# Mixing after the product with W: x transposed on VectorE, rows evicted and mixed per half

## The diff under test

The product with W is taken on unmixed x. A second load of x brings it with the depth in four groups of partitions (`x_re`), VectorE transposes it in 32x32 blocks (`transpose_x`), ScalarE takes the high part and GpSimd the low part (VectorE for tiles 0, 2 and 3). The order of W's depth is changed to match. Each half of the product, u, is evicted whole by ScalarE (`move_u`) and then mixed by one plain fp32 product with the mixing matrix as weights (`mix`); `tail` adds to that bank as before. Mixing matrices, router softmax and low-rank branch are done for pairs of tiles. The loads of W come first, and the order of the start is new: the first products stand ahead of the mixing matrices. PSUM is shared out anew: two banks for u, four for mixed first halves, one for mixed second halves.

```diff
 @block.sync
-            sp.dma_start(cond_sb[:], cond).then_inc(ld_cond, 16)
-            sp.dma_start(W0_sb[:], W0).then_inc(ld_w0, 16)
...
+            def load_r(t):
+                wait_past(sp, xT_ok, t - RBUFS + 1)
+                for q in range(DC):
+                    sp.dma_start(x_re[q * CH:(q + 1) * CH, t % RBUFS], x_q[t, q]).then_inc(ld_r[t % RBUFS], 16)
+            load_wb(0)
+            sp.dma_start(cond_sb[:], cond).then_inc(ld_cond, 16)
+            load_wb(1)
+            load_r(0)
+            sp.dma_start(W0_sb[:], W0).then_inc(ld_w0, 16)
...
 @block.gpsimd
+            def low_x(t):
+                pool.wait_ge(xT_h_ok, t + 1)
+                pool.tensor_tensor(xT_l[:, t % TBUFS], xT[:, t % 2], xT_h[:, t % TBUFS].bitcast(F32),
+                                   ALU.subtract).then_inc(xT_lp_ok, 1)
...
+            for p in range(2, PAIRS):
+                pool.wait_ge(brow_ok, p - 1)
+                mixing_matrices(p)
+                if p < PAIRS - 1:
+                    low_x(2 * p + 2)
+                    low_x(2 * p + 3)
...
+                bias_rows_of(p - 1)
 @block.tensor
-                for k in range(DC):
-                    last = pe.matmul(yT_bank(g, j)[:, k * P:(k + 1) * P], x_sb[:, j, k * P:(k + 1) * P], moving,
-                                     start=True, stop=True)
+                    for n, (a, w) in enumerate(((xT_h, WT_h), (xT_h, WT_l), (xT_l, WT_h))):
+                        last = pe.matmul(u_ps_of(t, h), a[:, t % TBUFS, c, :], w[:, c, h, 0:COLS[h]],
+                                         start=(c == 0 and n == 0), stop=(c == DC - 1 and n == 2))
+            def mix(t, h, bank):
+                pe.wait_ge(u_ok, 2 * t + h + 1)
+                pe.wait_ge(ablk_ok, t // 2 + 1)
+                return pe.matmul(banks[:, bank, 0:COLS[h]],
+                                 ablk[:, t // 2 % ABUFS, t % 2].rearrange("p s o -> p (s o)"),
+                                 u[:, t % UBUFS, h, 0:COLS[h]], start=True, stop=True)
...
+            transposes_w(3)
+            product(0, 0)
...
+            for p in range(2, PAIRS - 1):
+                product(2 * p, 0)
+                core_pair(p - 2)
+                mix_first(2 * p - 2)
+                mix_first(2 * p - 1)
+                product(2 * p, 1)
+                mix_second(2 * p - 4)
+                tail(2 * p - 4)
+                product(2 * p + 1, 0)
+                mix_second(2 * p - 3)
+                tail(2 * p - 3)
+                product(2 * p + 1, 1)
+                z_transposes(p - 1)
...
+            product(31, 1)
+            core_pair(14)
+            mix_second(28)
+            mix_second(29)
+            tail(28)
+            tail(29)
+            z_transposes(15)
+            mix_second(31)
+            mix_second(30)
+            core_pair(15)
+            tail(30)
+            tail(31)
 @block.scalar
-                act.activation(yT_h[:, j % YBUFS].rearrange("p c t -> p (c t)"), yT_bank(g, j),
-                               ACT.Copy).then_inc(yT_h_ok, 1)
+            def high_x(t):
+                act.wait_ge(xT_ok, t + 1)
+                wait_past(act, u_ps, 2 * (t - TBUFS) + 2)
+                act.activation(xT_h[:, t % TBUFS], xT[:, t % 2], ACT.Copy).then_inc(xT_h_ok, 1)
+            def move_u(t, h):
+                act.wait_ge(u_ps, 2 * t + h + 1)
+                wait_past(act, tail_ps, t - UBUFS + 1)
+                act.activation(u[:, t % UBUFS, h, 0:COLS[h]], u_ps_of(t, h), ACT.Copy).then_inc(u_ok, 1)
 @block.vector
-                low(yT_l[:, j % YBUFS].rearrange("p c t -> p (c t)"), yT_bank(g, j),
-                    yT_h[:, j % YBUFS].rearrange("p c t -> p (c t)")).then_inc(yT_l_ok, 1)
+            def transpose_x(t):
+                dve.wait_ge(ld_r[t % RBUFS], 16 * DC * (t // RBUFS + 1))
+                if t >= 2:
+                    dve.wait_ge(xT_h_ok, t - 1)
+                    wait_low_x(dve, t - 2)
+                dve.transpose(xT[:, t % 2].rearrange("p c (s i) -> p c s i", s=SPT),
+                              x_re[:, t % RBUFS].rearrange("p s (d c) -> p c s d", c=DC)).then_inc(xT_ok, 1)
...
+            for p in range(2, PAIRS - 1):
+                low_mT(p - 2)
+                small_columns(p - 1)
+                transpose_x(2 * p + 3)
+                final(2 * p - 4)
+                routed(p - 1)
+                final(2 * p - 3)
+                low_zT(p - 1)
+                if 2 * p + 4 < TILES:
+                    transpose_x(2 * p + 4)
```

More of the change, by code:

```diff
@@ L12 @@
 P = 128
-GROUP = 8
-WARM = {"start": 9, "condT": 3, "h1": 2, "h2": 4, "att": 2, "ablk": 3, "y0": 4}
+WARM = {"start": 12, "condT": 2, "h1": 2}
 def adaln_ffn(nc, x, cond, W0, b0, W1, b1, W2, b2, weight, bias_k, W_base, b_base, A_w, B_w,
@@ L25, in adaln_ffn @@
     TILES = BATCH * CH // P
[L26 removed]
+    PAIRS = TILES // 2
+    LAST = TILES - 1
     DC = D // P
     OH = O // 2
+    OB = O // P
     SM = R + E
@@ L34, in adaln_ffn @@
     SK = SPT * KC
-    ABUFS = 4
[L36 to L44, removed]
+    assert E * R == P and O == DC * P and D % P == 0 and KO % P == 0 and TILES % 8 == 0 and BATCH == P
+    assert DC == SPT and CH == 32
+    HIGH, MIDDLE, LOW, BIAS = 0, 32, 64, 96
+    NBIAS = 5
+    XBUFS = 8
+    OBUFS = 8
+    RBUFS = 8
+    TBUFS = 4
+    UBUFS = 6
+    ABUFS = 4
+    x_t = x.rearrange("(t s) c d -> t (s c) d", s=SPT)
+    out_t = out.rearrange("(t s) c d -> t (s c) d", s=SPT)
+    x_q = x.rearrange("(t s) i (q e) -> t q i s e", s=SPT, q=DC)
     with ExitStack() as ctx:
@@ new lines, in adaln_ffn @@
+        x_sb = sb("x_sb", [P, XBUFS, D])
+        xT = sb("xT", [P, 2, DC, P])
+        xT_h = sb("xT_h", [P, TBUFS, DC, P], F32R)
+        xT_l = sb("xT_l", [P, TBUFS, DC, P], F32R)
+        u = sb("u", [P, UBUFS, 2, COLS[0]])
+        small = sb("small", [P, 2, SM])
+        nmax = sb("nmax", [P, 2])
+        eprob = sb("eprob", [P, 2, E])
+        esum = sb("esum", [P, 2])
+        rinv = sb("rinv", [P, 2])
+        prob = sb("prob", [P, 2, E])
+        z = sb("z", [P, 2, E, R])
+        zT_h = sb("zT_h", [P, 2 * P], F32R)
@@ L139, in adaln_ffn @@
[L139 to L170, removed]
+        R1, U0 = 4, 5
+        w_banks = [banks[:, c] for c in range(OB)]
+        arT = banks[:, R1, 0:DC * SM]
+        kwrep_ps = banks[:, R1, 0:KO]
@@ new lines, in adaln_ffn, with u_bank, r1_bank @@
+        attcol_ps = banks[:, R1, 0:TILES * KC]
+        bwT = banks[0:2 * R, 3]
+        wsumT = banks[0:OB, 2, 0:P]
+        attm_ps = pz[0:SK, 0:TILES]
+        aggb_col_ps = pz[:, P:P + TILES]
+        aggb_row_ps = pz[0:TILES, 2 * P:3 * P]
+        wsum_bc = pz[:, 3 * P:3 * P + SM]
+        zT_ps_t = pz[:, 0:2 * P]
+        mT_ps_t = pz[0:BIAS, 2 * P:4 * P]
+        def u_bank(t, h):
+            return h if t == 1 else U0 + h
+        def r1_bank(t):
+            return {29: U0, 31: U0 + 1}.get(t, R1)
@@ L205, in adaln_ffn, with wait_low_x @@
         core_h_ok, core_l_ok = sem("core_h_ok"), sem("core_l_ok")
[L207 to L211, removed]
+        xT_ok, xT_h_ok, xT_ld_ok, xT_lp_ok = sem("xT_ok"), sem("xT_h_ok"), sem("xT_ld_ok"), sem("xT_lp_ok")
+        u_ps, u_ok, mix_ps = sem("u_ps"), sem("u_ok"), sem("mix_ps")
+        small_ok, nmax_ok, eprob_ok, rinv_ok, prob_ok, z_ok = (
+            sem("small_ok"), sem("nmax_ok"), sem("eprob_ok"), sem("rinv_ok"), sem("prob_ok"), sem("z_ok"))
         zT_ps, zT_h_ok, zT_l_ok = sem("zT_ps"), sem("zT_h_ok"), sem("zT_l_ok")
-        mT_ps, mT_h_ok, mT_l_ok = sem("mT_ps"), sem("mT_h_ok"), sem("mT_l_ok")
-        brow_ok = sem("brow_ok")
+        mT_ps, mT_h_ok, mT_l_ok, brow_ok = sem("mT_ps"), sem("mT_h_ok"), sem("mT_l_ok"), sem("brow_ok")
         tail_ps, final_ok = sem("tail_ps"), sem("final_ok")
         block = ctx.enter_context(nc.Block())
-        def tile_of(g, j):
-            return g * GROUP + j
         def wait_past(eng, semaphore, n):
-            if not (isinstance(n, int) and n <= 0):
+            if n > 0:
                 eng.wait_ge(semaphore, n)
[L230 to L257, removed]
+        LOW_ON_DVE = (0, 2, 3)
+        def wait_low_x(eng, t):
+            if t in LOW_ON_DVE:
+                eng.wait_ge(xT_ld_ok, 2 * LOW_ON_DVE.index(t) + 2)
+            elif t == 1:
+                eng.wait_ge(xT_lp_ok, 1)
+            elif t >= 4:
+                eng.wait_ge(xT_lp_ok, t - 2)
         @block.sync
@@ L294, in _ @@
                              wsum_hl[:, part, :].bitcast(F32)).then_inc(tail_rows, 16)
[L295 to L300, removed]
+            for t in range(6, RBUFS):
+                load_r(t)
+            for t in range(2, XBUFS):
+                load_x(t)
+            for t in range(RBUFS, RBUFS + 3):
+                load_r(t)
+            for t in range(TILES):
+                if t == LAST:
@@ L316, in _ @@
-            run(sp, step)
-            for j in range(GROUP):
-                sp.wait_ge(stored[j], 16 * (GROUPS + (1 if j == GROUP - 1 else 0)))
```

(285 more changed lines are left out.)

509 lines of the change are left out of this document (189 added, 320 removed).

## What the kernel has to compute

```python
h = gelu(cond @ W0 + b0); h = gelu(h @ W1 + b1)
att = softmax(h @ W2 + b2)                                  # [128, 8]
agg_w = einsum('bk,koi->boi', att, weight[..., 0])          # 32x32 per batch element
y = einsum('boi,bih->boh', agg_w, x) + (att @ bias_k)[:, :, None]
result = einsum('bsd,od->bso', y, W_base) + b_base          # 512 -> 512
ax = einsum('bsd,rd->bsr', y, A_w)                          # 16 columns
probs = softmax(einsum('bsd,ed->bse', y, router_w))         # 8 columns
mixed = einsum('bseq,bse->bsq', einsum('bsr,erq->bseq', ax, cores), probs)
return x + result + einsum('bsr,or->bso', mixed, B_w) * 2.0
```

## The kernel as it stood

| what | value |
|---|---|
| time, median of 3 (lowest, highest) | 161.84 us (161.81, 161.86) |
| profiled execution: its time, its span | 161.78 us, 159.8 us |
| PE (TensorE) busy | 152.0 us, 95% |
| DVE (VectorE), ACT (ScalarE), POOL (GpSimd) busy | 93.8, 52.2, 78.3 us |
| PE share of the chain that ended last | 87% |
| PE busy in tenths, 40 slices of 4 us | 6999999999999999999999999999999999999961 |
| DMA | 18.48 MB in 11,599 packets, mean 116 GB/s |

### One profiled run, no edit

The page is one execution under the profiler, slowest core; times in us unless marked ns, Lnnn a source line. Parts: engine busy times, 40 slices in busy tenths (PEclk is TensorE's granted clock), DMA queues, the critical chain, the costliest instruction groups (busy, mean ns, idle before and its releaser), DMA issues.

```text
span 159.8 us, 3579 instructions
## 1 busy us (share of the span) xinstructions
PE 152.0 (95%) x1227; PEld 148.6 (93%) x1227; DVE 93.8 (59%) x260; ACT 52.2 (33%) x155; POOL 78.3 (49%) x190
## 2 busy tenths in 40 slices
PE   6999999999999999999999999999999999999961
PEld 6778889999999999999999999999999999999950
DVE  2587375656574746555565748474655556474653
ACT  1657653141333333242314233332324131423210
POOL 7958888887556363636455654636363500010000
PEclk9999999999999999999999999999999999999998
DMA  3880332432416070705234251605261523030033
GB/s 58 270 289 0 80 100 104 140 128 91 174 66 201 4 259 4 236 27 185 82 93 173 88 178 47 217 4 198 67 211 56 189 74 135 2 120 11 1 135 131
DMA packets 11599, 18.48 MB, mean 116 GB/s; under 512 B 2179, under 2 KB 2947, under 8 KB 11582
## 3 DMA queue, kind: packets, MB, share of 16 engines
q1 hardware_dynamic: 10812, 18.12, 34.1%
q0 software_dynamic: 192, 0.13, 0.4%
q10 hardware_dynamic: 578, 0.01, 0.2%
HBM read 9.80 MB, written 8.39 MB: 114 GB/s over the span
## 4 chain that ended last, share of the span: by engine, by line
PE 87%; DVE 6%; ACT 2%; issue 2%; DVEq 0%; POOL 0%; POOLq 0%; ACTq 0%
PE pm L444 36%; PE pq L444 19%; PE px L424 17%; PE pm L472 3%; PE pz L454 2%; PE pq L480 2%; PE pq L472 1%; PE pz L459 1%; DVE WT_l L725 1%; PE pz L460 1%; PE px L444 1%; DVE yT_l L725 1%; ACT L658 1%; DVE out_sb L784 1%; PE pq L424 1%
## 5 line engine op out<-in xcount | busy, mean ns | idle before, releaser
L444 PE MATMUL pm<-WT_h,yT_h 128*128 128x256 f32 (+1 forms) x172 | 52.9, 307 | 0.3 <-DVE yT_l L725 0.3
L444 PE MATMUL pm<-WT_h,yT_l 128*128 128x256 f32 (+1 forms) x172 | 49.2, 286 | 0.0
L444 PE MATMUL pm<-WT_l,yT_h 128*128 128x256 f32 (+1 forms) x172 | 49.2, 286 | 0.0
L444 PEld LDWEIGHTS pm<-WT_h,yT_h 128*128 128x128 f32 x172 | 32.5, 189 | 0.5 <-issue 0.5
L424 PE MATMUL px<-ablk,x_sb 128*128 128x128 f32 x248 | 32.7, 275 | 0.1
L444 PEld LDWEIGHTS pm<-WT_l,yT_h 128*128 128x128 f32 x172 | 32.5, 189 | 0.0
L444 PEld LDWEIGHTS pm<-WT_h,yT_l 128*128 128x128 f32 x172 | 32.4, 188 | 0.0
L424 PEld LDWEIGHTS px<-ablk,x_sb 128*128 128x128 f32 x248 | 30.4, 191 | 0.3 <-DVE WT_l L725 0.3
L616 ACT ACTIVATE eprob<-small,nmax 128x8 f32<-128x8 f32 x32 | 9.6, 301 | 55.3 <-DVE nmax L740 55.3
L370 POOL TENSOR_TENSOR ablk<-term,bmask 128x128 f32<-128x128 f32 x31 | 12.4, 401 | 30.2 <-PE px L424 29.4
L444 PE MATMUL pq<-WT_h,yT_h 128*128 128x280 f32 (+1 forms) x80 | 24.6, 308 | 0.0
(11 more groups left out here) (146 smaller groups left out, 211.7 us busy)
## 6 DMA issues: line engine op xcount, KB each, us to landing
x_sb<-in_x_dram SPq DMA_DIRECT2D x32, 256.0 KB, 3.5
out_dram<-out_sb SPq DMA_DIRECT2D x31, 256.0 KB, 2.3
Wb_sb<-in_L_ffn_W_base_dram SPq DMA_DIRECT2D x4, 256.0 KB, 4.3
out_dram<-out_sb SPq DMA_DIRECT2D x2, 128.0 KB, 2.0
W_sb<-in_L_cond_W_dram SPq DMA_DIRECT2D x2, 64.0 KB, 2.9
cond_sb<-in_cond_dram SPq DMA_DIRECT2D x1, 64.0 KB, 2.4
Bw_sb<-in_L_ffn_B_w_dram POOLq DMA_DIRECT2D x2, 32.0 KB, 5.3
bias_rows<-aggb_hl SPq DMA_DIRECT2D x3, 16.0 KB, 2.2
```

Source lines behind the costliest of these rows:

```text
L444: last = pe.matmul(acc(t, half)[:, 0:COLS[half]], s[:, j % YBUFS, k, :], w[:, k, half, 0:COLS[half]], start=(k == 0 and n == 0), stop=(k = ...
```

## On the chip

The edit cost 7.3% of the run time.

The kernel became slower: 173.51 us median (172.79 to 174.82, four runs) against 161.84 us, a ratio of 1.073 with a 95% interval of 1.065 to 1.081. The forecast was 157.0 us with a range of 153.5 to 163.0. The profiled execution took 174.18 us, a little above the median, so its span grew by 12.6 us.

A forecast was written before the change was run, and what follows sets the result against it. The prediction took TensorE to bound the kernel (busy 152.0 of 159.8 us) and summed 161.84 - 4 (start) - 2 (end) + 1 (VectorE) to about 157. It forecast 157.0 us, range 153.5 to 163.0.

The forecast's parts named there:

- a gain of 4 us: Start: unmixed x needs only W and a transposed x, so the first product begins at an estimated 10 us, gaining about 4.
- a loss of 1 us in the start: Start: 1 us taken off for VectorE, which does W's split and four transposes there.
- a gain of 2 us at the end: End: TensorE is half idle for 10 us (slices 39 and 40); the last tiles' mixing products move in, worth 2 us.
- the 3 of the forecast: Start: the gain of about 4 us, with 1 us taken off for VectorE.
- the 0.67 us of the estimate: VectorE: a 128x512 transpose had no measured row, so the 669 ns split of y served as its estimate.
- a pair of tiles takes 8.70 us, as forecast: Steady part: 8.7 us per pair expected; mixing goes from four products in 0.89 us to two in 0.93 us per tile.
- the 7.4 that was reckoned: GpSimd per pair: 4.9 us plus two subtractions at up to 1.26 us make 7.4 of 8.66 us.
- the strongest way to slower: GpSimd needs 9.5 us a pair beside VectorE; TensorE waits 0.8 us in 13 pairs, over 10 us, giving 167 us.

## Afterwards

### Why the prediction was wrong

The kernel became 11.7 us slower because of its start and its end; the steady part between them is as it was. The forecast summed a gain of 4 us and a loss of 1 us in the start and a gain of 2 us at the end. In the two traces, whose spans differ by 12.6 us, the way to tile 8's product is 6.3 us longer (57.24 against 50.92 us), eleven pairs of tiles in the middle 0.3 us, and the stretch from tile 30's product to the end 6.0 us (19.47 against 13.52 us).

**The main cause in the start is the order of the loads.** The x that VectorE transposes was loaded, for tiles 4 to 7, behind waits of SyncE for results that the network on cond gives at 25.8 us and the row sums of W later still, and tile 8's behind those; VectorE stood idle 9.8 us for them, in four waits, and TensorE behind it. With nothing changed but these loads of tiles 4 to 7 (and the loads of x that `final` adds, for tiles 2 to 7) put ahead of the waits, the kernel took 167.9 us instead of 173.5, and the waits for the loads of x that VectorE transposes fell from 10.9 to 0.5 us; some 0.8 us of the gain is an earlier first product, which the moved loads stand behind. With the loads of cond, W0 and W1 at the front as well it took 165.6 us, and tile 8 began at 48.4 us, 2.6 us earlier than in the kernel before; in another run with this start, where the granted clock was 0.97 instead of 1.00, it began at 49.6 us. So the new form has the shorter start, once it is fed, by 1.3 to 2.6 us and not by the 3 of the forecast.

**The step that failed first** was the one that took the first product from 14 us to an estimated 10, on the ground that unmixed x needs only W and a transposed x. The dependence was read rightly, the queues were not. W0 was now issued at 4.03 us behind 0.8 MB of W and x and landed at 9.1; TensorE's order puts the second transpose of W behind the product with W0; and the first product began at 14.23 us, no earlier than before (14.17). The twelve products of that half then took 1.2 us longer than before, 0.23 us apart instead of 0.13. With cond, W0 and W1 loaded first it began at 12.0 us, and the kernel took 171.9 us. The forecast also gave the start a single deduction of 1 us, for VectorE, and put the loads that stand behind waits at nothing, though the change itself places them there; that term is the larger one, 5.6 us by the run that moved them.

**The second step that failed** was the end: mixing products were to fill slices in which TensorE was half idle, a gain of 2 us. (The forecast spoke of 10 us; its two slices cover 8.0, and TensorE's idle time after the start of tile 30 was 13.52 - 8.61 = 4.9 us.) The end became 6.0 us longer. The chain that ended last in the kernel after, from the last tail of tile 27 (start, length, what), shows no long stretch of TensorE: `final` of tile 27 frees a bank, then come mixing, softmax and z of the last pair and the tails of the pair before it; `final` of tile 28 frees the next bank, and mixing, the product with the cores and the tails of the last pair follow.

```profile
159.74 0.25 PE banks L460 x2
160.11 0.70 DVE out_sb L763
160.86 0.75 PE banks L410 x2
161.70 0.22 DVE small L725
162.36 0.48 ACT eprob L595 x3
163.34 0.42 DVE z L738
163.80 0.43 DVE tail_s L704
164.36 0.49 PE banks L460 x2
164.97 0.77 DVE out_sb L757 x2
165.78 0.70 PE banks L410 x2
166.75 0.39 ACT tail_s L605
167.16 0.43 DVE tail_s L704
167.73 0.61 PE banks L460 x3
168.59 0.51 DVEq L55
169.10 0.66 DVE out_sb L757 x2
```

The kernel before had products with W left to put between such waits: its last one starts at 155.81 us, 4.0 us ahead of its end. In the kernel after the last one starts at 162.74 us, and 9.7 us follow, in which the low-rank chains of two pairs run one after the other. The low-rank branch now runs a pair further behind: the tails of tile 28 begin 149.65 - 146.28 = 3.4 us after tile 30's product in the kernel before, and 164.36 - 152.93 = 11.4 us after it in the kernel after. Here are that tail and the last product on TensorE before, then the last product after:

```profile
149.65 0.50 PE L472 MATMUL pm<-tail_w,tail_s 128*128 128x256 f32 x2
...
155.81 0.28 PE L444 MATMUL pm<-WT_h,yT_l 128*128 128x256 f32 x1
```

```profile
162.74 0.28 PE L401 MATMUL banks<-WT_h,xT_l 128*128 128x256 f32 x1
```

TensorE's busy time in the end rose from 8.61 to 14.01 us, mostly by this mixing, so its work is the first suspect; that was tried. With both reorderings of the loads and the ten mixing products of the end left out (but for 24 columns in four of them), TensorE was busy 3.6 us less there, and the stretch fell by 1.6 us only, from 19.5 to 17.9. So the work itself accounts for 1.6 of the 6.0 us, and 4.4 us remain without it. That the two chains in a row make up these is read from the traces; no run took them apart or moved the mixing's waits for banks, and to that extent the cause of the end stays open.

**VectorE's transposes were mis-sized.** They take 1.10 us, not the 0.67 us of the estimate. Yet they are not the main cause: with half of each transpose left out of the kernel as it was, the time fell to 171.3 us, and part of that was an earlier first product; with both reorderings of the loads as well it fell by 1.6 us, from 165.6 to 164.0.

**What was right:** a pair of tiles takes 8.70 us, as forecast, so two mixing products on 280 and 256 columns (0.47 and 0.43 us on the chain) cost as much as four on 128 (0.89 us). GpSimd keeps up with 69.07 / 11 = 6.3 us a pair, below the 7.4 that was reckoned, so the strongest way to slower that was named (GpSimd at 9.5 us a pair, 167 us) did not happen; the slowdown came another way.

### What to carry to other kernels

Where a change removes a long dependence from the start, read the issue queues next: for each early load, write down which waits of the issuing engine and how many bytes stand ahead of it, and when its first reader wants it. Loads that wait for nothing belong ahead of the queue's first wait. And where a change puts small dependent steps further behind the big work, look at the end: what big work is left to put between the last tiles' steps? Here 3.6 us of TensorE's work taken from the end shortened it by 1.6 us only.

### What the runs showed of the hardware

- A VectorE transpose of 128x512 fp32 in 32x32 blocks, read with a step of four elements, took 1.10 us, and of 128x256 0.64 us: (1106 - 637) / 256 = 1.8 ns an element. The Trainium skill, "Vector Engine (DVE) Microarchitecture Reference", section 3.8, says that the transposing front end is pipelined for one element per cycle per lane. The Trainium skill, "VectorE: DVE Perf Modes", section "Specifications", gives 0.96 GHz for the clock; by the two an estimate is 1.0 ns an element. The measured slope is slower, and the measurement decides. Whether the step of the reads does it was not tried.
- VectorE's `prob`, 16 elements a partition, took 0.17 us where GpSimd was idle and 1.06 us beside GpSimd's split of x, ending 0.03 us after it (80.42 + 1.06 against 80.17 + 1.28):

```profile
80.42 1.06 DVE L734 TENSOR_TENSOR prob<-eprob,rinv 128x16 f32<-128x16 f32 x1
```

```profile
80.17 1.28 POOL L296 TENSOR_TENSOR xT_l<-xT,xT_h 128x512 fp32r<-128x512 f32 x1 [1.31 <-ACT xT_h L585]
```

```profile
158.69 0.17 DVE L734 TENSOR_TENSOR prob<-eprob,rinv 128x16 f32<-128x16 f32 x1
```

  The Trainium skill, "SBUF — State Buffer", section "SBUF: two separate sides", says that a VectorE instruction with two SBUF inputs and a GpSimd instruction that reads SBUF exclude each other for the whole instruction; this trace agrees. No cost of it shows in the steady part, where a pair took 8.70 us against 8.67 before.
- After the idle time in the start the granted clock of TensorE fell to 0.76 and 0.81 in two stretches of 4 us, so part of them ran at the 1.2 GHz level. TensorE had stood idle 2.27 us just before the products at 33.43 us, and was busy 2.39 us of the first of these two stretches. With both reorderings of the loads it read 1.00 up to tile 8 in one run and 0.97 in another with the same start.

```profile
32.00:36.00 4.00, 2.39 (x12) 2.10 (x12) 3.37 (x9) 3.06 (x12) 2.60 (x3) 0.76 0.19 56
36.00:40.00 4.00, 3.80 (x22) 3.62 (x23) 1.19 (x3) 1.29 (x4) 3.62 (x6) 0.81 0.18 52
```
